# Second attention: operand copies in 48 transfers instead of 96, maxima that wait for the spans they read, values placed ahead of the maxima

### What is the reference?

```python
x = x + _L1_attn_ref(_layernorm(x, axis=-1), Wq, Wk, Wv, Wp, bp)

def _L1_attn_ref(x, Wq, Wk, Wv, Wp, bp):
    B, N, C = x.shape                       # 1, 2048, 128
    H, D = (NUM_HEADS, HEAD_DIM)            # 16, 8
    q = (x @ Wq.T).reshape(B, N, H, D).transpose(0, 2, 1, 3)
    k = (x @ Wk.T).reshape(B, N, H, D).transpose(0, 2, 1, 3)
    v = (x @ Wv.T).reshape(B, N, H, D).transpose(0, 2, 1, 3)
    bias = alibi_slopes(H)[:, None, None] * rel
    score = jnp.einsum('bhnd,bhmd->bhnm', q, k) / SCALE + bias[None]
    attn = jax.nn.softmax(score, axis=-1)
    ...
```

### What was edited?

The copies go out in another order and with wider columns: queries of chunk 0; keys of chunks 0 and 1 in one; keys of chunks 2 and 3 in one; queries of chunks 1 to 3 in one. Each of these four groups is 12 transfers. The maxima wait for the first two groups at tile 0, for the third at tile 16, and for the last at unit 4; ScalarE's first exponential waits for all. The 16 value products move: eight stand before the last chunk's `qk`, four behind it, and four behind tile 1 of the maxima; their PSUM banks become 4, 5, 7, 4.

```diff
+VALUE_BANKS = ((4, 5, 4, 5), (4, 5, 7, 4))
...
-                for c in range(NC):
-                    for s in (1, 0):
-
-                        sp.wait_ge(high_ready[1], 2 * c + s + 1)
-                        sp.wait_ge(low_ready[1], 2 * c + s + 1)
-                        first = c * CHUNK + s * PAD
-                        cols = slice(first, first + CHUNK)
-                        rows_of, source = ((QA1, q_parts), (KA1, k_parts))[s]
-                        for i in range(NPAIR):
-                            for par in range(2):
-                                sp.dma_start(rows_of[64 * par + i:64 * par + HD * NPAIR:NPAIR, :, cols],
-                                             source[par:P:2, PAIRS[i][s], cols]).then_inc(pair_in[c], 16)
+                def second_parts(s, chunks, landed):
+
+                    last = chunks[-1]
+                    sp.wait_ge(high_ready[1], 2 * last + s + 1)
+                    sp.wait_ge(low_ready[1], 2 * last + s + 1)
+                    cols = slice(s * PAD + chunks[0] * CHUNK, s * PAD + (last + 1) * CHUNK)
+                    rows_of, source = ((QA1, q_parts), (KA1, k_parts))[s]
+                    for i in range(NPAIR):
+                        for par in range(2):
+                            sp.dma_start(rows_of[64 * par + i:64 * par + HD * NPAIR:NPAIR, :, cols],
+                                         source[par:P:2, PAIRS[i][s], cols]).then_inc(landed, 16)
+
+                second_parts(0, (0,), q1_in)
+                second_parts(1, (0, 1), k1_in[0])
+                second_parts(1, (2, 3), k1_in[1])
+                second_parts(0, (1, 2, 3), q1_rest_in)
...
                 for b in blocks:
                     k = b // 4
-                    if b % 4 == 0 and k >= 2:
-                        pe.wait_ge(v_ready[n], k - 1)
+                    if b % 4 == 0 and k >= (2, 3)[n]:
+                        pe.wait_ge(v_ready[n], (k - 1, 1)[n])
                     first = PAD + b * P
-                    mm = pe.matmul(ps[:, 4 + k % 2, (b % 4) * P:(b % 4 + 1) * P], XT[:, first:first + P],
+                    mm = pe.matmul(ps[:, VALUE_BANKS[n][k], (b % 4) * P:(b % 4 + 1) * P], XT[:, first:first + P],
...
                 if c >= 2:
                     qk(1, c - 2)
-
-            pe.wait_ge(x_ready[2], NC)
+                if c == NC:
+
+                    pe.wait_ge(x_ready[2], NC)
+                    values(1, range(2 * TPC))
+
+            values(1, range(2 * TPC, 3 * TPC))
             pe.wait_ge(low_ready[1], 2 * NC)
...
+                if i == 0 and k == 0 and u == G:
+
+                    pe.wait_ge(q1_rest_in, 16 * 2 * NPAIR)
...
                 if k == 0:
-                    pe.wait_ge(pair_in[0], 16 * 4 * NPAIR)
-                    pe.wait_ge(pair_in[1], 16 * 4 * NPAIR)
+                    pe.wait_ge(q1_in, 16 * 2 * NPAIR)
+                    pe.wait_ge(k1_in[0], 16 * 2 * NPAIR)
                 if k == 16:
 
-                    pe.wait_ge(pair_in[2], 16 * 4 * NPAIR)
-                    pe.wait_ge(pair_in[3], 16 * 4 * NPAIR)
+                    pe.wait_ge(k1_in[1], 16 * 2 * NPAIR)
                 a_piece(0, k, 0)
                 a_piece(0, k, 1)
-                if k < NT:
-
-                    values(1, [k])
+                if k == 1:
+
+                    values(1, range(3 * TPC, NT))
...
-            act.wait_ge(pair_in[NC - 1], 16 * 4 * NPAIR)
+            act.wait_ge(q1_in, 16 * 2 * NPAIR)
+            for n in range(2):
+                act.wait_ge(k1_in[n], 16 * 2 * NPAIR)
+            act.wait_ge(q1_rest_in, 16 * 2 * NPAIR)
```

More of the change, by code:

```diff
@@ L259, in build @@
         k_in = [sem(f"k_in{c}") for c in range(NC)]
-        pair_in = [sem(f"pair_in{c}") for c in range(NC)]
+        q1_in = sem("q1_in")
+        q1_rest_in = sem("q1_rest_in")
+        k1_in = [sem(f"k1_in{n}") for n in range(2)]
         zeroed = [sem(f"zeroed{n}") for n in L]
@@ L845, in keep_values @@
                     ins = act.activation(V[:, b, :, 0:HD],
-                                         ps[:, 4 + k % 2, b % 4 * P:(b % 4 + 1) * P].rearrange("p (h d) -> p h d", h=H),
+                                         ps[:, VALUE_BANKS[n][k], b % 4 * P:(b % 4 + 1) * P].rearrange("p (h d) -> p h d", h=H),
                                          ACT.Copy)
```

### What does the profiler show before the change?

One profiled execution on the slowest core, in us unless ns is written; L12 is line 12 of the kernel. 1 busy time (PEld: TensorE's weight loads), 2 busy tenths in 40 slices (PEclk: granted clock), 3 DMA queues, 4 the chain that ended last, 5 costly groups with the idle time before them and its releaser, 6 DMA issues. The chain is left out here.

```text
span 1007.6 us, 19017 instructions
## 1 busy us (share of the span) xinstructions
PE 867.0 (86%) x7240; PEld 281.8 (28%) x7240; DVE 779.7 (77%) x1019; ACT 666.8 (66%) x1336; POOL 80.5 (8%) x262
## 2 busy tenths in 40 slices
PE   3567777528799999999999999999999999887998
PEld 1345565303011111111111111111111111136357
DVE  5544457636899999999999999999999999025743
ACT  2434444611068888888888888888888888975320
POOL 6022112400000000000000000000000000002000
PEclk9877877865579999999999999999999999997999
DMA  3332001133000000000000000000000000020001
GB/s 102 93 97 75 7 2 24 51 96 99 6 1 2 1 1 2 1 2 2 1 1 2 1 2 2 1 1 1 2 1 1 2 1 1 2 54 1 1 11 32
DMA packets 22954, 19.79 MB, mean 20 GB/s; under 512 B 4484, under 2 KB 22276, under 8 KB 22852
## 3 DMA queue, kind: packets, MB, share of 16 engines
q1 hardware_dynamic: 22000, 18.39, 6.6%
q10 hardware_dynamic: 864, 0.20, 0.1%
HBM read 4.50 MB, written 1.05 MB: 6 GB/s over the span
## 5 line engine op out<-in xcount | busy, mean ns | idle before, releaser
L1197 DVE TENSOR_REDUCE rawmax<-ps 128x1 f32<-128x1024 f32 x512 | 603.1, 1220 | 44.4 <-PE ps L630 40.4
L953 ACT ACTIVATE QA<-ps 128x512 f32<-128x512 f32 x1024 | 529.1, 624 | 79.5 <-PE ps L651 76.8
L630 PE MATMUL ps<-KA,QA 51*128 51x512 bf16 x1024 | 324.0, 402 | 46.2 <-DMA QA<-big 18.6
L651 PE MATMUL ps<-QA,KA 54*128 54x512 bf16 x1024 | 336.1, 386 | 3.7 <-ACT QA L953 1.5
L662 PE MATMUL ps<-QA,vflat 128*9 128x512 f32 x2048 | 268.5, 596 | 3.4 <-ACT QA L953 1.3
L630 PEld LDWEIGHTS ps<-KA,QA 51*128 51x128 bf16 x1024 | 59.8, 95 | 376.9 <-DVE rawmax L1197 321.9
L651 PEld LDWEIGHTS ps<-QA,KA 54*128 54x128 bf16 x1024 | 73.8, 93 | 106.3 <-ACT QA L953 101.7
L1412 POOL TENSOR_TENSOR minus_max<-zero,rowmax 128x16 f32<-128x16 f32 x16 | 3.6, 223 | 633.4 <-DVE rowmax L1207 633.4
L662 PEld LDWEIGHTS ps<-QA,vflat 128*9 128x9 f32 x2048 | 30.4, 88 | 65.3 <-issue 50.4
L1123 DVE RECIPROCAL rz<-ps 128x16 f32<-128x16 f32 x32 | 8.2, 257 | 49.6 <-PE ps L453 49.4
L1096 DVE TENSOR_REDUCE rawmax<-ps 128x8 f32<-128x768 f32 x32 | 29.8, 955 | 21.6 <-PE ps L512 21.0
(11 more groups left out here) (152 smaller groups left out, 636.9 us busy)
## 6 DMA issues: line engine op xcount, KB each, us to landing
QA<-big SPq DMA_DIRECT2D x96, 64.0 KB
KA<-big SPq DMA_DIRECT2D x72, 64.0 KB
KA<-big SPq DMA_DIRECT2D x24, 66.0 KB
X<-in_x SPq DMA_DIRECT2D x4, 256.0 KB, 3.5
QA<-mrow SPq DMA_DIRECT2D x64, 3.0 KB
out<-X SPq DMA_DIRECT2D x4, 256.0 KB, 2.3
QA<-mrow ACTq DMA_DIRECT2D x32, 6.0 KB
KA<-in_ones SPq DMA_DIRECT2D x4, 97.5 KB
```

Source lines behind the costliest of these rows:

```text
L630: mm = pe.matmul(ps[:, 2 * (k % 2) + i, :], QA1[r0:r0 + ROWS_A, j, q0:q0 + P], KA1[r0:r0 + ROWS_A, j, k0:k0 + CHUNK], start=True, stop=True)
L651: pe.matmul(ps[:, ring_bank(r), :], KA1[r0:r0 + ROWS_B, j, PAD + kt * P:PAD + (kt + 1) * P], QA1[r0:r0 + ROWS_B, j, q0:q0 + CHUNK], start= ...
L953: act.activation(PR1[:, (kt % 4) * HG + hh, :], ps[:, ring_bank(r), :], ACT.Exp, scale=HD ** 0.5)\
L1197: v.tensor_reduce(rawmax[:, u % 2, col:col + 1], ps[:, 2 * (k % 2):2 * (k % 2) + 2, :], AX.XY, ALU.max)\
```

### How long did it take before?

| | before |
|---|---|
| time, median of 3 (us) | 1012.87 |
| the profiled execution: its own time / its span (us) | 1009.42 / 1007.6 |
| TensorE busy (share of the span) | 867.0 us (86%) |
| VectorE busy | 779.7 us (77%) |
| ScalarE busy | 666.8 us (66%) |
| SyncE's DMA queue: packets, MB | 22000, 18.39 |

### What was predicted before the run?

The prediction took copy issue, 0.66 us a transfer, as the bound; tile 16 at 212.5 + 1 + 16 x 1.18 + about 2 = 234.5 us instead of 255.05 us moves the rest up 20.5 us: 992.5 us, between 986 and 1000 us.

### Did it help?

New time over old: 0.9752, so faster.

The changed kernel takes 987.56 us, the median of 4 runs (985.06 to 990.39), against 1013.3 us before in the same comparison: a ratio of 0.9752, 95% interval 0.9708 to 0.9796. By the medians that is 25.7 us less.

The account below looks back on a forecast made before the run.

Parts of the forecast that it names:

- The main cause: Second attention's front: the kernel waits for its copies, and issuing sets the pace at 0.66 us a transfer.
- A transfer of 128 KB: SyncE's copy queue: a wider transfer still takes 0.66 us to issue.
- the 204 us of the forecast: Copy queue: keys of chunks 0 and 1 are out at 204 us and landed at 206 us.
- The rival that the issue grows with the bytes: Copy queue: first keys land at 214 us, the next at 230 us; gain still about 18 us; no chance given.
- The first tile: Start of unit 0's maxima: forecast at about 212.5 us, against 221.97 us before.
- the eight value products ahead of the last chunk's projection: TensorE before the maxima: 6.5 us, pushing the last chunk's split from 206.1 to about 211 us.
- the four products behind them: TensorE before the first tile: with these four more products the maxima begin at about 212.5 us.
- The last four products: Among the first 16 tiles of maxima: they add about 2 us before tile 16 is reduced.
- Tile 16: Unit 0's maxima on VectorE: reduced at 234.5 us instead of 255.05 us; everything behind it moves up by 20.5 us.
- The way to slower: TensorE's clock: half clock stays 60 us more of the loop, some 30 us lost, about 1022 us; slower 0.03.
- the 20.5 us of the forecast: From tile 16 onward: the chain of maxima, exponentials and sums moves up by 20.5 us.

### Why was the prediction right?

The forecast was 992.5 us, between 986 and 1000 us; the measured time is 987.56 us, against 1013.3 us before. The main cause is the one that it named: the second attention's front waited for operand copies whose pace is set by issuing, 0.66 us a transfer, and the change puts the spans that are needed first ahead. The front ends with the score maxima of the first unit, unit 0: 32 tiles, each made by TensorE and reduced by VectorE. TensorE's wait in front of the first tile fell from 18.63 to 1.91 us; VectorE's 5.51 us in front of tile 16, the first tile that reads the keys of chunks 2 and 3, went to nothing; and the length from the last normalisation to the end of unit 0's maxima fell from 78.40 to 51.69 us.

Runs that add the parts one after the other divide these 26.7 us, by one trace of each. Moving 12 of the 16 products that make the values out of the tiles, with the copies left as they were, shortened this length by 0.8 us and left the time at 0.9998 of before: tile 16's wait for copies grew from 5.51 to 12.53 us. Letting tiles wait only for the spans that they read brought 8.1 us more, putting the keys ahead of the queries that aren't needed yet 12.8 us, and sending 48 transfers instead of 96 another 5.0 us. The shares depend on the sequence: with everything else of the change in place, moving the value products is worth 60.09 - 51.69 = 8.4 us, and with the old order and waits, 48 transfers and moved values together shorten the length by 17.9 us.

Point by point:

- A transfer of 128 KB was taken to cost the queue what one of 64 KB costs, 0.66 us. It does: with 48 transfers in the old order, twelve of 128 KB were issued in 7.82 us. In the changed kernel the first keys were out at 206.16 us; the earlier stages ended 2.2 us later there than in the trace before, and without that it is the 204 us of the forecast. The rival that the issue grows with the bytes, worth some 2.5 us, didn't occur up to this size.
- The first tile was forecast at 212.5 us. It began at 210.58 us, although in that execution the earlier stages ended 2.2 us later, so the forecast was late by about 4 us. This step was mis-sized: the eight value products ahead of the last chunk's projection were priced at 6.5 us, from 0.79 us each, and took 2.38 us, 0.30 us each. They delayed the last chunk's split by about 2 us instead of 5 (from the last normalisation to the split's end it is 10.6 us before and 12.9 us after), and the four products behind them, priced at some 1.5 us, did not hold up the first tile, which began 0.05 us after the split.
- The 0.79 us came from one product alone between two tiles, at a granted clock of 0.50. Two things were different at the new place. The products stand together: in the run with 96 transfers in the new order, four of them in a row at 0.50 took 2.07 us, 0.52 us each. And the clock was higher: four at 1.00 took 1.05 us in the same run, 0.26 us each, and from 202 to 207 us in the changed kernel the clock was 0.74.

```profile
205.90 1.05 PE L438 MATMUL ps<-wqkv,ring 128*128 128x128 f32 x8
...
215.05 2.07 PE L438 MATMUL ps<-wqkv,ring 128*128 128x128 f32 x8
```

- The last four products were to cost VectorE about 2 us between the tiles; it idled 0.33 us behind tile 1 and then ran through.
- Tile 16 was forecast at 234.5 us instead of 255.05 us, 20.5 us earlier. By its row it began at 213.98 + 14 x 35.33 / 30 = 230.5 us, 24.6 us earlier, and the rest of the kernel moved with it: 733.7 us remain behind unit 0's maxima before, 733.95 us after.
- The way to slower, a half clock that lasts 60 us longer into the loop over the units, didn't occur. The granted clock leaves 0.50 in the window from 287 to 292 us before, and after in the window from 262 to 272 us, about 24 us earlier, with the loop itself.

So the mechanism stood, and the size was off by one term: of the 26.7 us by which the front got shorter the forecast had 20.5 us, and the 6 us between them are nearly all the price of the moved products, which was taken from a product alone between two tiles at the lower clock.

The measured time lies near the range's lower end. Measured a second time, the change took 985.79 us against 1009.22 us, 23.4 us less: the time itself is then just under 986 us, since the kernel before was faster too, and the gain is nearer to the 20.5 us of the forecast.

What the medians say and the traces don't: with the whole change except the moved products, the length up to the end of unit 0's maxima was 18.3 us shorter, while the time fell by 16.4 us. The earlier stages end anywhere from 190.55 to 198.62 us in the profiled executions, which covers such a difference, but why they vary wasn't tried.

### What carries over to other kernels?

When copies are paced by the transfer and not by bytes, count the transfers that stand ahead of the first thing that is read, and send those first; what is read units later can stay late at little cost (with 96 transfers in the new order the last queries went out at 252 us, and the kernel behind unit 0's maxima took 735.0 us, against 733.95 us with the change). Before work is moved off an engine, look whether the next wait on that path is for something else: moved alone, 8 us of TensorE work changed nothing, and behind early copies the same move was worth 8.4 us. Price moved work by rows from a place like the one where it goes, with the same clock and the same neighbours: one value product took 0.79 us alone between tiles at a clock of 0.50, 0.52 us in a row of four at 0.50, and 0.26 us in a row of four at 1.00.

### What did the runs show of the hardware that was not expected?

The issue time of a transfer on the SyncE queue hardly depends on its size: 3.01 us for four of 3 KB (0.75 us each), 7.82 us for twelve of 64 KB and 7.82 us for twelve of 128 KB (0.65 us each); only the twelve of 192 KB took more, 10.22 us (0.85 us each). The DMA engines were not the limit at 64 KB, with a mean busy share of 0.34, and when the bytes doubled at the same pace the share rose to 0.53 (204 to 219 us, in the run with 48 transfers in the old order). The Trainium skill, on the page "DMA: Bandwidth & Descriptors", section "Rules for kernel authors", advises to coalesce many small transfers, as one under 64 KB is mostly overhead; the traces agree, with 0.75 us for a transfer of 3 KB and 0.65 us for one of 64 KB, and here the pace still went by the transfer at 64 and 128 KB.

TensorE's granted clock stayed at 0.50, its lower level of 1.2 GHz, from 222 to 249 us before, while the engine was busy, as the profile counts it, for 27.00 of 27.00 us with the products for maxima and values. The Trainium skill, on the page "TensorE: Matmul & The Clock Gate", section "What's actually happening", says that "the default state is throttled, and activity releases the throttle". In this stretch 27 us of busy time didn't release it; the clock rose after the loop over the units, with the products for its exponentials and sums, had begun, at 282.42 us before and 257.94 us after. These windows after the change show it:

```profile
252.00:262.00 10.00, 8.82 (x27) 1.34 (x25) 9.85 (x9) 4.68 (x8) 0.00 (x0) 0.50 0.01 3
262.00:272.00 10.00, 9.63 (x60) 1.77 (x60) 8.57 (x8) 7.49 (x16) 0.00 (x0) 0.80 0.00 0
272.00:282.00 10.00, 9.73 (x72) 1.74 (x64) 9.91 (x10) 8.75 (x18) 0.00 (x0) 1.00 0.01 2
```

The clock is the third number from the end: 0.50, 0.80, 1.00. What in the loop lifts it, no run here separates.
